# Loads of a macaron block: large ones on one queue, bands made on the core, a bias spread by a matmul

## The chip, the cores and the metric

The kernel runs on the 8 cores of one Trainium2 chip, one program on all of them, each with its own part of the sequence. The metric is the device time of the slowest core in microseconds. On TensorE (PE) matmuls run, on VectorE (DVE) and ScalarE (ACT) the elementwise work, on GpSimd (POOL) some of it; SyncE (SP) and ScalarE issue the DMAs.

## The reference

A block of three residual steps over x of 2048 rows and 128 channels: half a mixture-of-experts feed-forward, local attention, half a feed-forward again, each on a layer norm.

```python
def ffn(x, gate_w, w1, w2, w3):                 # 8 experts, 64 hidden, top 2
    scores = softmax(x @ gate_w)
    scale = scores where among the top 2, else 0
    xs = scale.T[:, :, None] * x
    h = silu(xs @ w1) * (xs @ w3)
    return (h @ w2).sum(over experts)

def attention(x, in_proj_w, in_proj_b, out_w, out_b):   # 16 heads of 8 channels
    q, k, v = split(x @ in_proj_w.T + in_proj_b)
    scores = q k^T / sqrt(8), -inf where |i - j| > 64
    return softmax(scores) v @ out_w.T + out_b

x = x + 0.5 * ffn(layernorm(x), ...)
x = x + attention(layernorm(x), ...)
x = x + 0.5 * ffn(layernorm(x), ...)
```

## The kernel before, in words

Each core owns 256 rows, in two tiles of 128 (INNER and OUTER), and computes the first feed-forward also for a third tile, HALO, which holds the 64 rows on either side that its attention windows reach. The program is written engine by engine: five functions, one for each queue, in which the order of the instructions is the order of the code, and semaphores (`wait_ge`, `then_inc`) join the engines. Nothing plans it at run time.

The loads are issued at the start, before anything else, on two queues. SP (lines 323 to 328) issues x of the two own tiles, x of the halo, the first half of w1, the first half of w3, w2, and the bands. ACT (lines 689 to 693) issues `small` (router weights and a row of expert numbers), the second halves of w1 and w3, `w[:, EH:]` (the four attention matrices, three bias columns and a mask), and the output bias, which one DMA spreads over 128 partitions. The bands are a bf16 array of 128 rows by 2 x 192 keys that holds 0 where a query may see a key and -1e38 where not; the host makes them, per core, since the outermost cores have no neighbour on one side. VectorE reads them in `extremes` (line 605), for the attention scores.

TensorE begins with nine filler matmuls (`idle`, line 831) on constants, transposes the two centred own tiles (797), computes their router logits (801, eight columns), transposes the halo tile, runs three fillers, waits for w1, and computes `up` (805) of INNER and OUTER, the halo's logits, `up3` (810) with w3, the halo's `up`, then the transposes of the hidden tiles (819) and `down` with w2 (825). VectorE makes the statistics of the own tiles (402, 406), centres them (420), does the halo's statistics when its x is there, takes the top 8 of the logits (425), centres the halo tile between the two, and builds the gate scales; the first product with them is `gated` (468), which reads `up` from PSUM. ScalarE copies transposed tiles from PSUM (697) and takes the exponentials (702). GpSimd makes the identity (364, 366), two constants (368, 369), the rstd of the own tiles (373) and of the halo (339), products of gates (348), the halo's marks (355), and near the end of the attention's start `x1b`, x1 plus the output bias (394).

Of the kernel before, what the change touches and what calls it, by code (L numbers as in the profile page):

```python
# [20 lines left out]
ALU = mybir.AluOpType  # L21
# [3 lines left out]
T, C = 2048, 128  # L25
P = 128
# [37 lines left out]
def allocate(nc, ctx):  # L64
    m = Shared()

    def sb(name, shape, dt=F32):
        return ctx.enter_context(nc.sbuf_tensor(name, shape, dt))

    def sem(name):  # L70
        return ctx.enter_context(nc.semaphore(name))


    m.x0 = sb("x0", [P, TILES, C])
    m.x1 = sb("x1", [P, TILES, C])
    m.x1b = sb("x1b", [P, OWN_TILES, C])
    m.x2 = sb("x2", [P, OWN_TILES, C])
    m.x3 = sb("x3", [P, OWN_TILES, C])

    m.small = sb("small", [C, 2 * E])  # L80
    m.gate, m.iota = m.small[:, 0:E], m.small[:, E:2 * E]
    m.ident = sb("ident", [P, P])[:]
    m.w13 = sb("w13", [C, 2 * EH])
    m.w1, m.w3 = m.w13[:, 0:EH], m.w13[:, EH:2 * EH]
    m.w = sb("w", [P, 2 * EH + 3 + GROUP])
    m.w2 = m.w[:, 0:EH].rearrange("p (n c) -> p n c", n=NCH)
    m.wq, m.wk, m.wv, m.wo = (m.w[:, EH + i * C:EH + (i + 1) * C] for i in range(4))
    m.bq, m.bk, m.bv = (m.w[:, 2 * EH + i:2 * EH + i + 1] for i in range(3))
    m.mine = m.w[:, 2 * EH + 3:]
    m.bo = sb("bo", [P, C])  # L90
    m.bands = sb("bands", [P, OWN_TILES, KEYS], BF16)
    m.mhalf = sb("mhalf", [P, OWN_TILES])

    m.in_x = sem("in_x")
    m.in_x_rest = sem("in_x_rest")
    m.in_small = sem("in_small")
    m.in_w1 = sem("in_w1")
    m.in_w3 = sem("in_w3")
    m.in_w2 = sem("in_w2")
    m.in_wa = sem("in_wa")  # L100
    m.in_bo = sem("in_bo")
    m.in_bands = sem("in_bands")
    m.mhalf_set = sem("mhalf_set")
    m.ones_set = sem("ones_set")
    m.ident_set = sem("ident_set")
    m.psum = ctx.enter_context(nc.psum_tensor("psum", [P, 8, 512], F32))
    return m
# [149 lines left out]
def psum_map(m, f1, n1, n2, f2, n3, j, a):  # L257

    bank = [m.psum[:, i, :] for i in range(8)]
    n1.xnT_ps = [bank[i][:, 0:P] for i in (2, 3, 6)]  # L260
    f1.logits = [bank[i][:, 0:E] for i in (4, 5, 7)]
    f1.a = [bank[i] for i in (0, 1, 6)]
    f1.b = [bank[i] for i in (2, 3, 7)]
    f1.hT_ps = [[bank[i][:, 0:2 * P] for i in pair] for pair in ((0, 1), (2, 3), (6, 7))]
    f1.y_ps = [bank[i][:, 0:C] for i in (4, 5, 6)]
    n2.xnT_ps = [bank[i][:, 0:P] for i in (0, 1, 7)]
    j.q_ps = [bank[i][:, 0:P] for i in (4, 5)]
    j.k_ps = [bank[i][:, 0:P] for i in (0, 1, 7)]
    j.v_ps = [bank[5][:, 0:6 * BLOCK], bank[7][:, P:P + 4 * BLOCK]]
    m.idle_ps = [bank[7], bank[3], bank[6]]  # L270

    a.score = [bank[0], bank[1], bank[2], bank[3]]
    a.pT_ps = [bank[4][:, 0:3 * P], bank[5][:, 0:3 * P]]
    a.ot_ps = bank[6][:, 0:2 * P]
    a.ox = bank[7][:, 0:2 * P]
    a.oT_ps = bank[7][:, 0:P]
    a.pj = bank[7][:, 0:C]

    n3.xnT_ps = [bank[i][:, 0:P] for i in (0, 2)]
    f2.logits = [bank[i][:, 0:E] for i in (1, 3)]  # L280
    f2.a = [bank[i] for i in (0, 2)]
    f2.b = [bank[i] for i in (1, 5)]
    f2.hT_ps = [[bank[i][:, 0:2 * P] for i in pair] for pair in ((0, 1), (2, 5))]
    f2.y_ps = [bank[i][:, 0:C] for i in (0, 2)]
# [36 lines left out]
def sync_program(nc, sp, d, m, j, a, f2):  # L321

    sp.dma_start(m.x0[:, INNER:HALO], d.x[:, INNER:HALO]).then_inc(m.in_x, 16)
    sp.dma_start(m.x0[:, HALO], d.x[:, HALO]).then_inc(m.in_x_rest, 16)
    sp.dma_start(m.w1[:, LOWER], d.w13[:, LOWER]).then_inc(m.in_w1, 16)
    sp.dma_start(m.w3[:, LOWER], d.w13[:, EH:EH + EH // 2]).then_inc(m.in_w3, 16)
    sp.dma_start(m.w[:, 0:EH], d.w[:, 0:EH]).then_inc(m.in_w2, 16)
    sp.dma_start(m.bands[:], d.bands).then_inc(m.in_bands, 16)

    for t in range(OWN_TILES):  # L330
        sp.wait_ge(f2.s_y, t + 1)
        sp.dma_start(d.out[t * P:(t + 1) * P, :], m.x3[:, t, :]).then_inc(a.s_out, 16)
    sp.wait_ge(a.s_out, 16 * OWN_TILES)


def gpsimd_program(nc, pool, m, n1, f1, n2, j, a, n3, f2):
    def rstd(n, t):
        pool.wait_ge(n.s_ve, t + 1)
        nc.gpsimd.tensor_tensor(n.rstd[:, t, :], n.ve[:, t, :], m.mhalf[:, 0:1], ALU.pow).then_inc(n.s_rstd, 1)  # L339

    def uv(f, t):
        pool.wait_ge(f.s_u, t + 1)
        pool.wait_ge(f.s_v, t + 1)
        nc.gpsimd.tensor_tensor(f.uv[:, t, :], f.u[:, t, :], f.v[:, t, :], ALU.mult).then_inc(f.s_uv[t], 2)
# [24 lines left out]
    nc.gpsimd.memset(j.v[:], 1.0).then_inc(j.s_ones, 1)

    pool.wait_ge(m.mhalf_set, 1)
    pool.wait_ge(n1.s_ve, OWN_TILES)
    nc.gpsimd.tensor_tensor(n1.rstd[:, INNER:HALO, 0], n1.ve[:, INNER:HALO, 0], m.mhalf[:], ALU.pow
                            ).then_inc(n1.s_rstd, OWN_TILES)
    rstd(n1, HALO)
    scaled_twice(f1, INNER)
    scaled_twice(f1, OUTER)
    marked(n1, f1, HALO)
    rstd(n2, INNER)
    scaled_twice(f1, HALO)  # L380
    rstd(n2, OUTER)

    pool.wait_ge(j.s_k, 3)
    nc.gpsimd.tensor_copy(j.k[:, OUTER, :, 0:2, :], j.k[:, INNER, :, 0:2, :]).then_inc(j.s_k_shared, 1)

    pool.wait_ge(j.s_q, 1)
    nc.gpsimd.tensor_tensor(j.qm[:, OUTER], j.q[:].unsqueeze(1).broadcast_to([C, GROUP, P]),
                            m.mine.unsqueeze(2).broadcast_to([C, GROUP, P]), ALU.mult).then_inc(j.s_qm[OUTER], 1)
    rstd(n2, HALO)

    pool.wait_ge(m.in_bo, 16)
    for t in range(OWN_TILES):
        pool.wait_ge(f1.s_y, t + 1)
        nc.gpsimd.tensor_tensor(m.x1b[:, t, :], m.x1[:, t, :], m.bo[:], ALU.add).then_inc(a.s_x1b, 1)

    rstd(n3, 0)
    rstd(n3, 1)


def vector_program(nc, dve, m, n1, f1, n2, j, a, n3, f2):  # L400
# [286 lines left out]

def scalar_program(nc, act, d, m, n1, f1, n2, j, a, n3, f2):
    act.dma_start(m.small[:], d.small).then_inc(m.in_small, 16)
    act.dma_start(m.w1[:, UPPER], d.w13[:, UPPER]).then_inc(m.in_w1, 16)  # L690
    act.dma_start(m.w3[:, UPPER], d.w13[:, EH + EH // 2:]).then_inc(m.in_w3, 16)
    act.dma_start(m.w[:, EH:], d.w[:, EH:]).then_inc(m.in_wa, 16)
    act.dma_start(m.bo[:], d.bo.partition_broadcast(P)).then_inc(m.in_bo, 16)

    def transposed(n, out, t):
        act.wait_ge(n.s_xnT_ps, t + 1)
# [25 lines left out]
    transposed(n1, f1.xnT[:, HALO, :], HALO)  # L722
    exponentials(n1, f1, INNER)
    exponentials(n1, f1, OUTER)
    tanh(f1, INNER)
    tanh(f1, OUTER)
    exponentials(n1, f1, HALO)
# [66 lines left out]
def tensor_program(nc, pe, m, n1, f1, n2, j, a, n3, f2):  # L794
# [44 lines left out]
    pe.wait_ge(m.in_small, 16)  # L839
    logits(n1, f1, INNER)  # L840
    logits(n1, f1, OUTER)
    transpose(n1, HALO)
    idle(IDLE_LOAD, 0)
    pe.wait_ge(m.in_w1, 32)
    up(f1, INNER)
    up(f1, OUTER)
    logits(n1, f1, HALO)
    pe.wait_ge(m.in_w3, 32)
    up3(f1, INNER)
    up3(f1, OUTER)  # L850
    up(f1, HALO)
# [268 lines left out]
```

## Time and profile before

| What | us |
|---|---|
| median of 3 runs | 67.45 |
| lowest and highest | 65.42 and 67.66 |
| the profiled execution | 65.26 |
| its slowest core, first to last instruction | 63.5 |
| busy PE, DVE, ACT, POOL on that core | 53.6, 42.6, 29.7, 13.3 |
| moved by DMA | 1.66 MB in all, nearly all of it in the first 10 us |

How to read it: the profiled execution's time is its slowest core's span and 1.76 us around it. Busy time is that in which an engine executes; for PE, matmuls are pipelined. "PE L805" is an instruction of TensorE from line 805; PEld is TensorE's load of the stationary operand, SPq and ACTq are the sequencers that issue DMAs. An arrow in brackets names what ended the idle time before an instruction.

### The profile page before, as it was taken

To read this page: it belongs to the slowest core of one execution; us is meant where nothing else is said; L and a number is where in the kernel's file an instruction comes from. 1 tells how busy PE (TensorE), PEld (TensorE's weight loads), DVE (VectorE), ACT (ScalarE), POOL (GpSimd) and SP (SyncE) were. 2 spreads that over 40 slices of the span, in tenths; PEclk is the share of its full clock that TensorE was granted. 3 is DMA by queue.
4 is the path that set the end of the run, shared out by engine and by line. 5 is a ranking of instruction groups with operands and counts; after the bars stand their busy time and mean duration, and the time that the engine had idled before them with its cause. 6 is when DMAs were issued, how large, how long until landed. Compare 5 with 4: busy or idle time off the path is not lost.

```text
span 63.5 us, 1680 instructions; the slowest of 8 cores (61.3 to 63.5 us)
## 1 busy us (share of the span) xinstructions
PE 53.6 (84%) x627; PEld 32.6 (51%) x627; DVE 42.6 (67%) x185; ACT 29.7 (47%) x84; POOL 13.3 (21%) x26
## 2 busy tenths in 40 slices
PE   4998999988999585997997999696497599998840
PEld 1346444427664453974665576364454363555530
DVE  0074825999596629969953999748646679989410
ACT  0073501804454139978964968849041152063400
POOL 5213301984178071008000000000300003000000
PEclk9999999999999999999999999999999999999999
DMA  0698650000000000000000000000000000000011
GB/s 0 140 245 194 170 146 0 0 0 0 0 5 0 0 10 0 0 5 0 0 10 0 0 0 10 0 0 10 0 0 0 0 15 0 0 0 0 0 41 41
DMA packets 1880, 1.66 MB, mean 26 GB/s; under 512 B 336, under 2 KB 1616, under 8 KB 1872
## 3 DMA queue, kind: packets, MB, share of 16 engines
q1 hardware_dynamic: 1152, 0.95, 5.6%
q10 hardware_dynamic: 720, 0.60, 4.5%
q8 instruction: 5, 0.08, 0.5%
q14 instruction: 3, 0.02, 0.1%
HBM read 1.42 MB, written 0.13 MB: 24 GB/s over the span
## 4 chain that ended last, share of the span: by engine, by line
PE 55%; DVE 29%; issue 6%; ACT 3%; POOL 2%; DVEq 0%
PE psum L831 9%; PE psum L916 9%; PE psum L902 6%; PE psum L825 5%; PE psum L805 4%; PE psum L938 4%; PE psum L945 4%; DVE a_sc L605 3%; PE psum L819 3%; PE psum L797 3%; PE psum L960 2%; DVE n_bnst L402 2%; DVE f_u L468 2%; DVE f_g L501 2%; DVE f_v L473 2%
## 5 line engine op out<-in xcount | busy, mean ns | idle before, releaser
L754 ACT ACTIVATE a_pr<-a_sc,a_mx 128x192 f32<-128x192 f32 x32 | 12.7, 446 | 3.8 <-DVE a_mx L605 3.8
L605 DVE CUSTOM_DVE_ANT_0 a_sc<-psum,bands 128x192 f32<-128x192 f32 x32 | 9.5, 354 | 4.7 <-PE psum L902 4.6
L831 PE MATMUL psum<-const-bfloat16-1.0 128*128 128x512 bf16 x33 | 11.4, 471 | 0.8 <-PEq L1097 0.8
L339 POOL TENSOR_TENSOR n_rstd<-n_ve,mhalf 128x1 f32<-128x1 f32 x6 | 3.8, 641 | 31.8 <-DVE n_ve L410 31.7
L916 PE MATMUL psum<-ident,a_pr 128*128 128x128 f32 x48 | 7.0, 280 | 0.1
L805 PE MATMUL psum<-w,f_xnT 128*128 128x512 f32 (+1 forms) x12 | 6.2, 622 | 0.0
L902 PE MATMUL psum<-k,qm 32*64 32x192 f32 x128 | 4.7, 346 | 1.7 <-DVE a_mx L605 1.0
L916 PEld LDWEIGHTS psum<-ident,a_pr 128*128 128x128 f32 x48 | 5.1, 140 | 1.8 <-issue 1.1
L712 ACT ACTIVATE f_hT<-psum 128x256 f32<-128x256 f32 x10 | 3.4, 382 | 5.2 <-PE psum L819 5.1
L831 PEld LDWEIGHTS psum<-const-bfloat16-1.0 128*128 128x128 bf16 x33 | 3.8, 117 | 3.9 <-issue 3.0
L825 PE MATMUL psum<-w,f_hT 128*128 128x128 f32 x40 | 5.5, 281 | 0.2 <-ACT f_hT L712 0.2
L825 PEld LDWEIGHTS psum<-w,f_hT 128*128 128x128 f32 x40 | 4.9, 191 | 1.6 <-ACT f_hT L712 0.9
L707 ACT ACTIVATE f_th<-f_u 128x512 f32<-128x512 f32 x5 | 3.2, 630 | 4.9 <-DVE f_u L468 4.9
L402 DVE BATCH_NORM_STATS2 n_bnst<-x 128x6 f32<-128x128 f32 x8 | 2.3, 292 | 4.5 <-DMA x<-in_x 4.3
L810 PE MATMUL psum<-w,f_xnT 128*128 128x512 f32 (+1 forms) x12 | 5.2, 529 | 0.0
L468 DVE TENSOR_TENSOR f_u<-psum,f_sc 128x512 f32<-128x512 f32 x5 | 3.5, 692 | 2.2 <-PE psum L805 1.5
L612 DVE COPY a_pT<-psum 128x384 f32<-128x384 f32 x8 | 4.4, 554 | 0.4 <-PE psum L916 0.4
L759 ACT ACTIVATE a_pT<-psum 128x384 f32<-128x384 f32 x8 | 3.8, 476 | 1.9 <-PE psum L916 1.9
L797 PE MATMUL psum<-ident,n_xn 128*128 128x128 f32 x8 | 2.6, 352 | 1.8 <-DVE n_xn L420 1.3
L819 PE MATMUL psum<-ident,f_h 128*128 128x128 f32 x20 | 3.4, 287 | 0.8 <-DVE f_h L487 0.6
L348 POOL TENSOR_TENSOR f_uu<-f_u,f_sc 128x512 f32<-128x512 f32 x3 | 3.1, 1053 | 3.4 <-DVE f_u L468 3.4
L819 PEld LDWEIGHTS psum<-ident,f_h 128*128 128x128 f32 x20 | 2.2, 141 | 3.1 <-DVE f_h L508 1.3
(76 smaller groups left out, 79.6 us busy)
## 6 DMA issues: line engine op xcount, KB each, us to landing
w<-in_w ACTq DMA_DIRECT2D x1, 259.5 KB, 6.6
w<-in_w ACTq DMA_DIRECT2D x2, 128.0 KB, 3.5
w<-in_w SPq DMA_DIRECT2D x2, 128.0 KB, 5.0
w<-in_w SPq DMA_DIRECT2D x1, 256.0 KB, 6.6
x<-in_x SPq DMA_DIRECT2D x1, 128.0 KB, 2.4
out<-x SPq DMA_DIRECT2D x2, 64.0 KB, 1.6
bands<-in_bands SPq DMA_DIRECT2D x1, 96.0 KB, 6.6
x<-in_x SPq DMA_DIRECT2D x1, 64.0 KB, 4.2
```

The lines of the kernel that those rows point to most:

```text
L468: nc.vector.tensor_tensor(by_expert(f.u[:, t, :]), by_expert(f.a[t]), f.sc[:, t, :].unsqueeze(2).broadcast_to([P, E, FH]), ALU.mult).then_ ...
L605: nc.vector.tensor_tensor_reduce(out=a.sc[:, pair, at], in0=a.score[i][:, 0:KEYS], in1=m.bands[:, head // H, :], scale=-HD ** -0.5, scalar ...
L612: nc.vector.tensor_copy(a.pT[:, pair, :], a.pT_ps[pair % 2]).then_inc(a.s_pT[0], 1)
L754: nc.scalar.activation(a.pr[:, pair, e * KEYS:(e + 1) * KEYS], a.sc[:, pair, e * KEYS:(e + 1) * KEYS], ACT.Exp, bias=a.mx[:, head:head + 1 ...
L797: nc.tensor.transpose(n.xnT_ps[t], n.xn[:, t, :], m.ident).then_inc(n.s_xnT_ps, 1)
L805: last = nc.tensor.matmul(f.a[t][:, half], f.xnT[:, t, :], m.w1[:, half], start=True, stop=True)
L810: last = nc.tensor.matmul(f.b[t][:, half], f.xnT[:, t, :], m.w3[:, half], start=True, stop=True)
L819: last = nc.tensor.transpose(f.hT_ps[t][i][:, c * P:(c + 1) * P], f.h[:, t, chunk], m.ident)
L825: last = nc.tensor.matmul(f.y_ps[t], f.hT[:, t, c, :], m.w2[:, c, :], start=(c == 0), stop=(c == NCH - 1))
L831: nc.tensor.matmul(m.idle_ps[bank][:, 0:columns], nc.const_aps.tensor(1.0, [P, P], BF16), nc.const_aps.tensor(1.0, [P, columns], BF16), st ...
L902: last = nc.tensor.matmul(a.score[i][block, 0:KEYS], j.qm[rows, t, member, block], j.k[rows, t, b].rearrange("c n k -> c (n k)"), start=Tr ...
L916: last = nc.tensor.transpose(a.pT_ps[pair % 2][:, n * P:(n + 1) * P], a.pr[:, pair, n * P:(n + 1) * P], m.ident)
```

## The change

The large loads all go on SP's queue in the order x own, w1 whole, w3 whole, w2, attention weights. ACT's queue carries `small`, x of the halo and the output bias as one row of 128 numbers. `small` is one column wider: it carries, per core, -1e38 for the rows whose outer keys do not exist.

The bands are no longer loaded. GpSimd clears them and sets the forbidden entries by four affine selections (`kept`), and adds the edge column to the last 64 keys of the outer tile.

The output bias is spread by a matmul of a row of ones with the row, into a PSUM bank that the second `up` uses next; ScalarE copies it to SBUF, and the second `up` waits for that copy. The PSUM slot and these semaphores are new.

```diff
@@ allocate, psum_map
-    m.small = sb("small", [C, 2 * E])
+    m.small = sb("small", [C, 2 * E + 1])
+    m.bo_row = sb("bo_row", [1, C])
+    m.bo_ps = bank[1][:, 0:C]
@@ sync_program
     sp.dma_start(m.x0[:, INNER:HALO], d.x[:, INNER:HALO]).then_inc(m.in_x, 16)
-    sp.dma_start(m.x0[:, HALO], d.x[:, HALO]).then_inc(m.in_x_rest, 16)
-    sp.dma_start(m.w1[:, LOWER], d.w13[:, LOWER]).then_inc(m.in_w1, 16)
-    sp.dma_start(m.w3[:, LOWER], d.w13[:, EH:EH + EH // 2]).then_inc(m.in_w3, 16)
+    sp.dma_start(m.w1, d.w13[:, 0:EH]).then_inc(m.in_w1, 16)
+    sp.dma_start(m.w3, d.w13[:, EH:]).then_inc(m.in_w3, 16)
     sp.dma_start(m.w[:, 0:EH], d.w[:, 0:EH]).then_inc(m.in_w2, 16)
-    sp.dma_start(m.bands[:], d.bands).then_inc(m.in_bands, 16)
+    sp.dma_start(m.w[:, EH:], d.w[:, EH:]).then_inc(m.in_wa, 16)
@@ gpsimd_program
     nc.gpsimd.memset(j.v[:], 1.0).then_inc(j.s_ones, 1)
+    nc.gpsimd.memset(m.bands[:], 0.0).then_inc(m.bands_clear, 1)
+
+    by_block = m.bands.rearrange("p t (n k) -> p (t n) k", n=3)
+
+    def kept(places, step, base, channel, fill):
+        there = by_block[:, places, :]
+        nc.gpsimd.affine_select(there, there, [[0, 2], [step, BLOCK]], ALU.is_ge, fill, base=base,
+                                channel_multiplier=channel).then_inc(m.bands_cut, 1)
+
+    after, before = slice(1, 6, 4), slice(2, 4)
+    pool.wait_ge(m.bands_clear, 1)
+    kept(after, 1, 0, -1, BIG)
+    kept(before, -1, 0, 1, BIG)
+    pool.wait_ge(m.bands_cut, 1)
+    kept(after, 1, BLOCK - 1, -1, 0.0)
+    pool.wait_ge(m.bands_cut, 2)
+    kept(before, 1, BLOCK, -1, BIG)
     pool.wait_ge(m.mhalf_set, 1)
     pool.wait_ge(n1.s_ve, OWN_TILES)
@@ after the two rstd
     rstd(n1, HALO)
+    pool.wait_ge(m.in_small, 16)
+    pool.wait_ge(m.bands_cut, 4)
+    edges = m.bands[:, OUTER, 2 * BLOCK:]
+    nc.gpsimd.tensor_scalar(edges, edges, m.edge, None, ALU.add).then_inc(m.bands_set, 1)
     scaled_twice(f1, INNER)
@@ before x1b
-    pool.wait_ge(m.in_bo, 16)
+    pool.wait_ge(m.bo_set, 1)
@@ vector_program
-    dve.wait_ge(m.in_bands, 16)
+    dve.wait_ge(m.bands_set, 1)
@@ scalar_program
     act.dma_start(m.small[:], d.small).then_inc(m.in_small, 16)
-    act.dma_start(m.w1[:, UPPER], d.w13[:, UPPER]).then_inc(m.in_w1, 16)
-    act.dma_start(m.w3[:, UPPER], d.w13[:, EH + EH // 2:]).then_inc(m.in_w3, 16)
-    act.dma_start(m.w[:, EH:], d.w[:, EH:]).then_inc(m.in_wa, 16)
-    act.dma_start(m.bo[:], d.bo.partition_broadcast(P)).then_inc(m.in_bo, 16)
+    act.dma_start(m.x0[:, HALO], d.x[:, HALO]).then_inc(m.in_x_rest, 16)
+    act.dma_start(m.bo_row[:], d.bo).then_inc(m.in_bo, 16)
@@
     exponentials(n1, f1, OUTER)
+    act.wait_ge(m.bo_ps_set, 1)
+    nc.scalar.activation(m.bo[:], m.bo_ps, ACT.Copy).then_inc(m.bo_set, 1)
     tanh(f1, INNER)
@@ tensor_program
     logits(n1, f1, OUTER)
+    pe.wait_ge(m.in_bo, 16)
+    pe.wait_ge(j.s_ones, 1)
+    ones = j.v[0:1].rearrange("p n h d -> p (n h d)")[:, 0:P]
+    nc.tensor.matmul(m.bo_ps, ones, m.bo_row[:], start=True, stop=True).then_inc(m.bo_ps_set, 1)
     transpose(n1, HALO)
     idle(IDLE_LOAD, 0)
-    pe.wait_ge(m.in_w1, 32)
+    pe.wait_ge(m.in_w1, 16)
     up(f1, INNER)
+    pe.wait_ge(m.bo_set, 1)
     up(f1, OUTER)
     logits(n1, f1, HALO)
-    pe.wait_ge(m.in_w3, 32)
+    pe.wait_ge(m.in_w3, 16)
```

## Rows read from the trace of the kernel before

**Rows 1.** The view of all cores: span and mean granted clock.
```profile
core 4: 62.0 us, clock 1.000
core 5: 61.3 us, clock 1.000
...
core 7: 63.5 us, clock 1.000
```

**Rows 2.** The timeline of core 7, start: start us, duration us, what, its count.
```profile
0.83 4.00 PE L831 MATMUL psum<-const-bfloat16-1.0 128*128 128x512 bf16 x9 [0.83 <-PEq L1097]
...
5.50 0.99 PE L801 MATMUL psum<-small,f_xnT 128*128 128x8 f32 x4 [0.24 <-ACT f_xnT L697]
...
6.59 0.48 PE L797 MATMUL psum<-ident,n_xn 128*128 128x128 f32 x1
...
6.81 0.16 DVE L519 SCALAR_TENSOR_TENSOR f_nmax<-f_top,n_rstd 128x2 f32<-128x2 f32 x1
6.86 1.49 PE L831 MATMUL psum<-const-bfloat16-1.0 128*128 128x512 bf16 x3
...
7.11 0.28 ACT L697 ACTIVATE f_xnT<-psum 128x128 f32<-128x128 f32 x1 [1.53 <-PE psum L797]
...
7.86 0.21 ACT L702 ACTIVATION_READ_ACCUMULATOR f_ex<-psum,f_nmax,n_rstd 128x1 f32 x1
...
8.14 2.83 PE L805 MATMUL psum<-w,f_xnT 128*128 128x512 f32 x4
...
10.10 0.69 DVE L468 TENSOR_TENSOR f_u<-psum,f_sc 128x512 f32<-128x512 f32 x1 [1.50 <-PE psum L805]
```

**Rows 3.** The timeline of core 0, the same stretch.
```profile
5.50 0.58 PE L801 MATMUL psum<-small,f_xnT 128*128 128x8 f32 x4 [0.30 <-ACT f_xnT L697]
...
7.21 1.88 PE L805 MATMUL psum<-w,f_xnT 128*128 128x512 f32 x4
...
8.35 0.69 DVE L468 TENSOR_TENSOR f_u<-psum,f_sc 128x512 f32<-128x512 f32 x1
```

**Rows 4.** The timeline of core 4: its first `up`.
```profile
7.46 1.98 PE L805 MATMUL psum<-w,f_xnT 128*128 128x512 f32 x4 [0.27 <-DMA w<-in_w]
```

**Rows 5.** The timeline of core 7: first uses of the later loads.
```profile
14.98 1.13 PE L825 MATMUL psum<-w,f_hT 128*128 128x128 f32 x8 [0.24 <-ACT f_hT L712]
...
19.33 0.43 PE L865 MATMUL psum<-xnT,w 128*128 128x128 f32 x2
...
23.43 0.36 DVE L605 CUSTOM_DVE_ANT_0 a_sc<-psum,bands 128x192 f32<-128x192 f32 x1 [1.71 <-PE psum L902]
```

**Rows 6.** ACT's third issue (timeline), then the view of issues: size, us to landing.
```profile
1.71 0.45 ACTq L691 DMA_DIRECT2D w<-in_w  x1
...
bands<-in_bands SPq DMA_DIRECT2D x1, 96.0 KB, 6.6
x<-in_x SPq DMA_DIRECT2D x1, 64.0 KB, 4.2
bo<-in_bo ACTq DMA_DIRECT2D x1, 64.0 KB, 6.8
small<-in_small ACTq DMA_DIRECT2D x1, 8.0 KB, 2.6
```

**Rows 7.** A window of core 7: stretch, busy of each engine, DMA share, GB/s.
```profile
1.00:5.00 4.00, 4.00 (x11) 1.50 (x9) 1.16 (x7) 1.28 (x1) 1.42 (x4) 1.00 0.72 163
```

**Rows 8.** The timeline of core 7: GpSimd.
```profile
1.07 0.29 POOL L366 TENSOR_SCALAR_AFFINE_SELECT ident<-ident 128x128 f32<-128x128 f32 x1
...
1.35 0.70 POOL L369 MEMSET v<- 128x720 f32 x1
...
4.55 0.72 POOL L373 TENSOR_TENSOR n_rstd<-n_ve,mhalf 128x2 f32<-128x2 f32 x1 [2.50 <-DVE n_ve L514]
...
10.87 2.04 POOL L348 TENSOR_TENSOR f_uu<-f_u,f_sc 128x512 f32<-128x512 f32 x2 [2.92 <-DVE f_u L468]
...
12.89 1.03 POOL L355 TENSOR_SCALAR f_each<-small,f_topi 128x8 f32<-128x8 f32 x2
```

More of the change, by code:

```diff
@@ L78, in allocate @@
     m.x3 = sb("x3", [P, OWN_TILES, C])
-    m.small = sb("small", [C, 2 * E])
-    m.gate, m.iota = m.small[:, 0:E], m.small[:, E:2 * E]
+    m.small = sb("small", [C, 2 * E + 1])
+    m.gate, m.iota, m.edge = m.small[:, 0:E], m.small[:, E:2 * E], m.small[:, 2 * E:2 * E + 1]
     m.ident = sb("ident", [P, P])[:]
@@ L101, in allocate @@
     m.in_bo = sem("in_bo")
-    m.in_bands = sem("in_bands")
+    m.bands_clear = sem("bands_clear")
+    m.bands_cut = sem("bands_cut")
+    m.bands_set = sem("bands_set")
+    m.bo_ps_set = sem("bo_ps_set")
+    m.bo_set = sem("bo_set")
     m.mhalf_set = sem("mhalf_set")
@@ L1046 @@
     import concourse.bacc as _bacc
-    import ml_dtypes
     from concourse.bass_utils import run_bass_kernel_spmd as _run
-    bf16 = ml_dtypes.bfloat16
     w1, w3 = (np.transpose(w, (1, 0, 2)).reshape(C, EH) for w in (L0_ffn_w1, L0_ffn_w3))
@@ L1066 @@
                             half - HALO_WIDTH, OWN + half]).reshape(TILES, 2, BLOCK)
-    def seen(a, b):
-        return np.abs(np.reshape(a, (-1, 1)) - np.reshape(b, (1, -1))) <= HALO_WIDTH
-    bands = np.stack([np.concatenate([seen(place[INNER, b], place[(INNER, OUTER, INNER), (b, b, 1 - b)])
-                                      for b in range(2)], axis=0),
-                      np.concatenate([seen(place[OUTER, b], place[:, b]) for b in range(2)], axis=0)], axis=1)
     common = {
-        "small": np.concatenate([L0_ffn_gate_w, iota], axis=1),
         "w13": np.concatenate([w1, w3], axis=1),
@@ L1079 @@
                             axis=1),
-        "bo": np.asarray(L0_attn_out_b),
+        "bo": np.reshape(L0_attn_out_b, (1, C)),
     }
@@ L1088 @@
         tiles = x[core * OWN + HALO_WIDTH + place.reshape(TILES, P)]
-        reach = bands.copy()
+        edge = np.zeros((2, BLOCK, 1), np.float32)
         if core == 0:
-            reach[0:BLOCK, OUTER, 2 * BLOCK:] = False
+            edge[0] = BIG
         if core == CORES - 1:
-            reach[BLOCK:, OUTER, 2 * BLOCK:] = False
+            edge[1] = BIG
         in_maps.append({**common, "x": np.ascontiguousarray(np.transpose(tiles, (1, 0, 2))),
-                        "bands": np.where(reach, 0.0, BIG).astype(bf16)})
+                        "small": np.concatenate([L0_ffn_gate_w, iota, edge.reshape(P, 1)], axis=1)})
     nc = _bacc.Bacc("TRN2", target_bir_lowering=False, num_devices=CORES)
@@ L1108 @@
     d.bo = dram("bo")
-    d.bands = dram("bands")
     d.out = nc.dram_tensor("out_0", (OWN, C), F32, kind="ExternalOutput").ap()
```

## The prediction

> **What bounds the kernel now.** I read the spans of all cores first, because the metric is the slowest one. Six cores end between 61.3 and 62.0 us, core 7 takes 63.5 [rows 1], and core 6 is its like: what separates core 7 from the six is worth 1.5 us, more than any wait for a transfer in this trace. So I laid the timelines of core 7 and core 0 side by side over the first 11 us, the only stretch that the change touches. Both start with nine filler matmuls. The four small logits matmuls then take 0.99 us on core 7 and 0.58 on core 0, and the four instructions of the first two `up` products start at 8.14 and 7.21 and take 2.83 and 1.88 [rows 2, 3]. A filler of 512 columns costs 4.00 / 9 = 0.44 us at the start of core 7 and still 1.49 / 3 = 0.50 at 6.86 [rows 2]: the array is on its 1.2 GHz level there, 512 / 1.2 = 0.43 us. An `up` instruction has 512 f32 columns; core 0 does it in 1.88 / 4 = 0.47 us [rows 3]. The last filler on core 7 is done at 6.86 + 1.49 = 8.35; VectorE, idle for 1.50 us, gets the first `up`, two instructions, at 10.10 [rows 2], so these take 0.85 each, and the whole four end at 8.14 + 2.83 = 10.97, as two slow and two fast ones would (8.35 + 1.70 + 0.94 = 10.99). So core 7's clock rises near 10.05 and core 0's ahead of its logits; the clock column, 1.00 for both, doesn't tell it, the durations do. VectorE's first gate product comes at 10.10 against 8.35 [rows 2, 3]: that is the difference between the cores.
>
> Are the loads late? On core 7 nothing waits for a weight: `up` stands right behind the fillers. On core 4 the wait exists and is 0.27 us [rows 4]. Behind it w2, the attention weights and the bands are first used at 14.98, 19.33 and 23.43 [rows 5]. The start is bound by TensorE and the short chain of x, statistics, transpose and logits, not by bandwidth.
>
> **The change part by part, against the profiled execution (65.26 us: the span of 63.5 and 1.76 around it).** The median shown, 67.45, is 2.2 above that execution; the lowest, 65.42, agrees with it. I forecast an execution of the kind profiled.
>
> *Loads.* The bytes fall by some 160 KB, the bands and the spread bias [rows 6], of which nothing is ahead of a weight in need. In the 4 us from 1.00 the engines moved 163 x 4 = 652 KB [rows 7]. w1 now has 128 + 256 + 64 + 8 = 456 KB in front of or beside it: at that rate moved at 1.0 + 456/163 = 3.8, near 4.3 as the rate starts low, landed by 5. Whether one queue alone moves as much as two no row shows. The lower end is half, 82 GB/s: w1 at 6.6, w3 at 9.7, w2 at 12.8, the rest at 16.0. Uses: `up` at 7.21 and 8.35, w3 behind the four `up` instructions at 9.09 on core 0 (7.21 + 1.88) and 10.97 on core 7, w2 at 14.98 and attention at 19.33 on core 7. At half rate w3 is late by 0.6 on core 0, which has 1.5 in hand, and nothing is late on core 7; the upper end, all in time, gains core 4's 0.27, on a core that isn't the slowest. 0 in the metric at both ends; I take the full rate. x's halo tile moves to ACT's queue, second there as it was on SP's, and landed 4.2 after its issue [rows 6]; earlier helps nobody, since VectorE centres that tile only behind the first logits' maximum, which waits for TensorE. 0. ACT and SP issue two loads and one load fewer; ACT's first work waits for TensorE's transposes. 0.
>
> *Bands on GpSimd.* A clear and four selections of 128 elements a row, behind the last old memset (1.35 + 0.70 = 2.05). The selection of 128 elements takes 0.29, the memset of 720 elements 0.70, and GpSimd's next instruction waited 2.50 us for VectorE and starts at 4.55 [rows 8]. So 0.4 + 4 x 0.3 = 1.6, done near 3.7: hidden, with 0.8 to spare. The upper end is a selection as dear as a multiply of 512 elements, 2.04 / 2 = 1.02 [rows 8]: done at 6.5, rstd 0.72 later at 7.3 instead of 5.3, past its first use at 6.81 by 0.5 [rows 2]. Core 7's VectorE has 1.50 of idle before the first product, and on a core of 62.0 it would show as 62.5. 0 at both ends. The addition of the edge column stands between the halo's rstd and the first multiply, before which GpSimd was idle for 2.92 us; an instruction of that form costs 1.03 / 2 = 0.5 [rows 8]. 0, up to 2.9. Nobody needs the bands before 23.43.
>
> *The bias as one row.* TensorE gets one f32 matmul of 128 columns. Such a product is two instructions, as the keys' projection, 0.43 us from the first's start to the second's end [rows 5]; what it takes of the array is a quarter of the 512-column `up` of two instructions, 0.94 / 4 = 0.24 at the high level and 1.70 / 4 = 0.43 at the low one, with a little for the new stationary operand 0.48. It stands between the logits, which end at 6.49 on core 7 (5.50 + 0.99), and the halo transpose at 6.59 [rows 2]: 0.10 of idle takes part of it, and transpose, fillers and `up` go back by 0.38. If the clock rises at the same 10.05 and not with the work, the last 0.38 of slow work are done in 0.19, and VectorE's product comes 0.2 later. I take that value, since core 0 and core 7 did the same nine fillers and rose over 4 us apart: the rise doesn't follow the work count. If it did, the cost is 0.4; if it came earlier, there is a gain (rival A). On core 0 the logits end at 6.08 at the high level; at most 0.24 is added, against 1.5 in hand. ACT's copy of the spread bias costs 0.28, as its copy of a transposed tile, and stands behind the second exponential, which ends at 8.07 on core 7 [rows 2]: set by 8.4, while the second `up` starts only at 10.05. GpSimd's x1b comes much later. 0.
>
> The Trainium skill, *TensorE: Matmul & The Clock Gate*, Part 1, says that the array starts throttled, that activity releases it, and that the point varies from run to run. Taken alone, more matmul work in that thin stretch could only help; by it the +0.2 would be rival A's gain.
>
> The sum: 65.26 + 0.2 + 0 for all else = **65.5 us**.
>
> **Rivals.** *A: all cores rise early.* The slow core has only eight-column logits and one transpose from 4.8 to 6.9, and the new matmul puts 128 columns there. For: two cores of eight missed the early rise, so little may tip them, and it may fall otherwise in any execution. Against: core 7 ran fillers from 6.86 on and rose only at 10.05. The slowest core becomes like core 4, 62.0, with 0.1 for the matmul: 62.1 + 1.76 = 63.9.
>
> *B, slower: the bias row comes late.* TensorE's queue now waits for a load of 0.5 KB ahead of the halo transpose, and the fillers and all `up` products stand behind it. It is ACT's third issue, and the third was at 1.71 before [rows 6]. ACT's first load took 2.6 us, x's halo 4.2, the old bias 6.8 [rows 6]: it lands between 4.3 and 8.5. I take 5.4, just behind the halo tile. It decides from 6.1 on. Landing at 7.2 makes 0.7 of idle on core 7 (from 6.49), and the array idles ahead of the fillers, so that the slow stretch may last another 1.5, the same distance as between core 7 and the others: 65.26 + 0.7 + 1.5 = 67.5.
>
> *C: one queue is slow,* at half the rate or somewhat above. w3 holds core 0's kind up to 62.6, core 7 not at all: still 65.5. It would speak in the landings and not in the time. *D: the order changes nothing and the matmul fits too*: 65.3, the sum with nothing added.
>
> **How the numbers follow.** The forecast with C and D 0.67, and their own range is 65.0 to 66.0; A 0.18; B 0.15. 2% is 1.3 us, about what a measurement of this kernel can tell from no change. A's 63.9 is 2.1% below, so a little of A counts as the same: faster 0.17; B is 3.4% above: slower 0.15; same 0.68. The range takes in A down to 63.8 and B up to 67.7, which also holds the runs shown (65.42 to 67.66).
>
> **What would show it.** Right: w1 lands by 5 or 6 and no core's `up` waits for a load; GpSimd's own rstd starts as before; a two-instruction matmul stands behind the logits; the slowest core is one with logits near 1 us, its first gate product near 10.3. Wrong: TensorE waiting for the bias row; the rstd of the own tiles starting past 5; all eight cores within 0.7 us of each other; or a second `up` that waits for ACT's copy on the slowest core.

## The result, and the profile after

The changed kernel takes 67.79 us in the median of 10 runs (67.33 to 68.06), the kernel before in the same comparison 65.52 (65.17 to 67.66). The ratio is 1.0366, 95% interval 1.0324 to 1.0407: slower by 3.7%. The forecast was 65.5, no change, with 63.8 to 67.7 as its range; the median lies just outside, and the sign is that of rival B, though not by B's mechanism. The profiled execution took 67.11 us, a little less than any of the ten; its span is 65.4 and 1.7 lie around it. Medians here and below take in executions in which the cores of a die were held up; ratios leave these out, which is why the two need not agree.

The view of all cores, to be read against [rows 1]: span and mean granted clock.

```profile
core 0: 65.2 us, clock 0.974
core 1: 62.1 us, clock 1.000
core 2: 63.7 us, clock 1.000
core 3: 65.4 us, clock 0.974
core 4: 62.0 us, clock 1.000
core 5: 65.0 us, clock 0.974
core 6: 62.0 us, clock 1.000
core 7: 65.2 us, clock 0.974
```

There are now three kinds of core. The fast ones (1, 4, 6) end at 62.0 to 62.1 as before. Core 2 is of the kind of the old core 7, with logits of 0.99 us and a late rise of the clock, and ends at 63.7 against 63.5; this text calls such cores late-clock cores. Four cores, one of each neighbouring pair, end at 65.0 to 65.4: a new kind. The timeline of one of them, core 3 (start us, duration us, what; in brackets the idle time ahead of it and what ended it):

```profile
2.55 1.03 POOL L381 TENSOR_SCALAR_AFFINE_SELECT bands<-bands 128x128 bf16<-128x128 bf16 x4
...
4.88 0.71 POOL L395 TENSOR_TENSOR n_rstd<-n_ve,mhalf 128x2 f32<-128x2 f32 x1 [1.30 <-DVE n_ve L540]
...
5.50 0.67 PE L827 MATMUL psum<-small,f_xnT 128*128 128x8 f32 x4 [0.25 <-ACT f_xnT L721]
6.97 0.48 PE L871 MATMUL psum<-bo_row,v 1*128 1x128 f32 x2 [0.80 <-DMA bo_row<-in_bo]
7.68 0.29 DVE L428 BATCH_NORM_STATS2 n_bnst<-x 128x6 f32<-128x128 f32 x1 [2.98 <-DMA x<-in_x]
...
8.57 0.33 PE L823 MATMUL psum<-ident,n_xn 128*128 128x128 f32 x1 [1.12 <-DVE n_xn L446]
...
8.74 1.13 PE L857 MATMUL psum<-const-bfloat16-1.0 128*128 128x512 bf16 x3
...
9.66 3.30 PE L831 MATMUL psum<-w,f_xnT 128*128 128x512 f32 x4
...
11.61 0.69 DVE L494 TENSOR_TENSOR f_u<-psum,f_sc 128x512 f32<-128x512 f32 x1 [1.18 <-PE psum L831]
```

VectorE stood idle for 2.98 us until x of the halo landed at 7.66. On the slowest core of before, core 7, it waited 1.11 and started at 5.48, and had 0.19 us left over ahead of the first logits' maximum:

```profile
5.48 0.29 DVE L402 BATCH_NORM_STATS2 n_bnst<-x 128x6 f32<-128x128 f32 x1 [1.11 <-DMA x<-in_x]
...
6.18 0.17 DVE L425 MAX8 f_top<-psum 128x8 f32<-128x8 f32 x1 [0.19 <-PE psum L801]
```

The halo's statistics, the centring, the halo transpose, the fillers and `up` follow from that: the transpose at 8.57 against 6.59, the first gate product at 11.61 against 10.10 [rows 2]. TensorE waited twice on the way, 0.80 us for the bias row and 1.12 for the centred tile. GpSimd's bands are done at 3.6 and its own rstd still waits 1.30 us for VectorE [rows 8]: they cost nothing. The chain that ended last begins with this load; the second and third line are the two pieces behind it:

```profile
1.23 6.43 DMA x<-in_x
7.66 0.02 issue
7.68 0.30 DVE n_bnst L428
```

Then the clock. Windows of core 3 (stretch, length, busy us of PE, PEld, DVE, ACT and POOL, then granted clock, DMA share, GB/s):

```profile
6.00:8.00 2.00, 0.66 (x4) 0.38 (x3) 0.29 (x1) 0.00 (x0) 0.00 (x0) 1.00 0.85 316
8.00:10.00 2.00, 1.43 (x5) 1.03 (x6) 1.62 (x13) 1.06 (x6) 0.72 (x2) 0.78 0.09 34
10.00:12.00 2.00, 2.00 (x3) 0.67 (x2) 0.78 (x3) 0.07 (x1) 0.28 (x1) 0.50 0.00 0
12.00:14.00 2.00, 2.00 (x7) 1.06 (x6) 1.40 (x6) 0.90 (x2) 1.27 (x2) 0.87 0.00 0
```

TensorE reached its 2.4 GHz level in the logits (0.67 us, between 0.58 and the late-clock cores' 0.99), was busy 0.66 of 2 us while the tile was missing, and `up` then ran at 0.50, the 1.2 GHz level: 3.30 us for what takes 1.88 on core 0 of before [rows 3]. So the wait was paid as idle time and, by 1.4 us more, as slow work.

And the load itself. Issue and landing of w1 (L330, SP's second) and of the halo tile (L716, ACT's second) on core 3:

```profile
L330 SPq DMA_DIRECT2D w<-in_w x1: 423/423/423, 1.2 to 1.2; - x1
DMA to landing us min/median/max: 6.2/6.2/6.2
```
```profile
L716 ACTq DMA_DIRECT2D x<-in_x x1: 442/442/442, 1.2 to 1.2; - x1
DMA to landing us min/median/max: 6.4/6.4/6.4
```

64 KB land with 256 KB, both issued at 1.23. On all eight cores the tile lands 0.2 to 0.6 us behind w1, be it early (4.3 and 4.5 us from issue to landing on core 4) or late. The Trainium skill, *DMA: Bandwidth & Descriptors*, under "Queues, rings and completion order", says that each DMA engine takes turns between the queues that have work for it, packet by packet. These landings agree: the tile has 128 rows of 512 B, w1 has 128 rows of 2 KB; if the engines take as many rows of the one as of the other, both are through together. That is an argument from the landings; no run shows the turns themselves. Why the whole lands at 5.5 on one core and at 7.5 on another is seen in the rates from 3 to 4 us, here of cores 3 and 4:

```profile
3.00:4.00 1.00, 1.00 (x4) 0.36 (x3) 0.46 (x3) 0.62 (x1) 0.58 (x3) 1.00 1.18 42
...
3.00:4.00 1.00, 1.00 (x4) 0.36 (x3) 0.94 (x6) 0.57 (x1) 0.58 (x3) 1.00 1.22 222
```

The DMA share is nearly the same, 1.18 and 1.22, the bytes are 42 and 222 GB/s. In the profiled execution one core of each neighbouring pair (0, 3, 5, 7) had 25 to 59 GB/s there, the others 178 to 222.

### The profile page after: what moved, and what is told of

It is laid out like the page before. It is cut to its first block, busy times and chain, and to the rows that moved or that the text cites. A ratio compares the mean times of both kernels' runs of the same rounds, so it can differ in the third digit from the quotient of the medians.

```text
span 65.4 us, 1693 instructions; the slowest of 8 cores (62.0 to 65.4 us)
## 1 busy us (share of the span) xinstructions
PE 53.7 (82%) x629; PEld 32.4 (50%) x629; DVE 42.4 (65%) x185; ACT 30.0 (46%) x85; POOL 15.2 (23%) x32
## 4 chain that ended last, share of the span: by engine, by line
PE 46%; DVE 29%; DMA 10%; issue 6%; ACT 2%; POOL 2%; ACTq 1%; DVEq 0%
DMA x<-in_x 10%; PE psum L947 8%; PE psum L933 6%; PE psum L851 5%; PE psum L831 5%; PE psum L969 4%; PE psum L976 4%; DVE a_sc L631 3%; DVE n_bnst L428 3%; PE psum L845 3%; PE psum L991 2%; DVE f_u L494 2%; PE psum L857 2%; DVE f_g L527 2%; PE psum L823 2%
## 5 line engine op out<-in xcount | busy, mean ns | idle before, releaser
L831 PE MATMUL psum<-w,f_xnT 128*128 128x512 f32 (+1 forms) x12 | 6.7, 665 | 0.0
L836 PE MATMUL psum<-w,f_xnT 128*128 128x512 f32 (+1 forms) x12 | 5.2, 529 | 0.0
L721 ACT ACTIVATE f_xnT<-psum 128x128 f32<-128x128 f32 x5 | 1.3, 276 | 6.0 <-PE psum L823 6.0
```

The lines of the kernel that those rows point to most:

```text
L831: last = nc.tensor.matmul(f.a[t][:, half], f.xnT[:, t, :], m.w1[:, half], start=True, stop=True)
L836: last = nc.tensor.matmul(f.b[t][:, half], f.xnT[:, t, :], m.w3[:, half], start=True, stop=True)
```

## The experiments

The names: those with a_ start from the changed kernel, those with b_ from the kernel before. The runs came in four comparisons, each on one chip with its own runs of the kernel before (medians 65.54, 66.43, 65.59 and 65.53).

**The halo tile back on SP's queue (a_halo_sp)**

```diff
     sp.dma_start(m.x0[:, INNER:HALO], ...)
+    sp.dma_start(m.x0[:, HALO], d.x[:, HALO]).then_inc(m.in_x_rest, 16)
     sp.dma_start(m.w1, d.w13[:, 0:EH])
-    act.dma_start(m.x0[:, HALO], d.x[:, HALO]).then_inc(m.in_x_rest, 16)
```

> The changed kernel with one load moved back: x of the halo second on SP's queue, ahead of w1, and no longer on ACT's. Theory T (the halo tile shares the engines with w1, w3, w2 and the attention weights, lands at 7.5 us on the cores whose reads are served late, TensorE idles 1.8 us behind it and then runs at half clock): the halo tile lands by 5.5 on every core, no granted clock below 1.00, time 65.5 (65.0 to 66.0). Rival R1 (TensorE's wait for the bias row, which lands as late as the halo tile): the wait stays near 0.8 us on some cores, time 66.5 to 67.5. Rival R2 (four full-width loads on one queue bring w1 late): up waits for w1, time above 66.5.

Measured: 66.53 (65.59 to 66.61, 4 runs), ratio 1.009 (0.987 to 1.032). VectorE starts the halo's statistics between 4.05 and 4.79 on every core, and no core has that 3 us wait. But the median did not reach 65.5, and two cores have a granted clock below 1.00 (0.973 on core 6, whose `up` waits for w1 and then runs slowly, 3.54 us); the interval takes in no change as well as 3%. The slowest cores are of the late-clock kind, with the bias's matmul in front of the transpose, and on four cores `up` waits 0.3 to 1.6 us for w1. So T holds for the tile, and something else may be left.

**The halo tile moved in the kernel before (b_halo_act)**

```diff
-    sp.dma_start(m.x0[:, HALO], d.x[:, HALO]).then_inc(m.in_x_rest, 16)
     act.dma_start(m.small[:], d.small)
+    act.dma_start(m.x0[:, HALO], d.x[:, HALO]).then_inc(m.in_x_rest, 16)
     act.dma_start(m.w1[:, UPPER], d.w13[:, UPPER])
```

> The kernel before with one load moved: x of the halo second on ACT's queue, behind small and ahead of ACT's halves of w1 and w3. Nothing of bands, bias or the whole loads. Theory T: the halo tile loses its place behind x own on the same queue; here only 128 KB loads compete with it in place of 256 KB ones, so it lands between 5.5 and 7 on the late cores, time 65.8 to 67. Rivals R1 and R2: 65.5, since neither bias row nor whole loads are there.

Measured: 65.43 (65.15 to 66.65, 4 runs), ratio 0.999 (0.987 to 1.011). The tile's statistics start between 4.8 and 5.8, later than before by some 0.5 us and in time. The price of 65.8 to 67 was wrong: changing the queue alone costs nothing that these runs can tell. What a wide load opposite does is tried below.

**Fillers while TensorE waits (a_fill)**

```diff
+    idle(8, 0)
     transpose(n1, HALO)
```

> The changed kernel with eight more filler matmuls ahead of the halo transpose, so that TensorE works while it waits. Theory T with the clock as part of the loss: the halo tile still lands at 7.5 on some cores, but their clock stays 1.00; the first gate product near 10.3 instead of 11.6; time 66.2 to 66.6 against 67.8. Were the loss the wait alone, without the clock: no gain, 67.8.

Measured: 68.95 (68.26 to 69.31, 4 runs), ratio 1.050 (1.035 to 1.066). Slower, not faster. Core 1 in its timeline:

```profile
7.21 0.48 PE L871 MATMUL psum<-bo_row,v 1*128 1x128 f32 x2 [1.13 <-DMA bo_row<-in_bo]
7.63 2.65 PE L857 MATMUL psum<-const-bfloat16-1.0 128*128 128x512 bf16 x8
...
10.07 0.42 PE L823 MATMUL psum<-ident,n_xn 128*128 128x128 f32 x1
```

The idle time lies partly ahead of the bias matmul, which the fillers don't cover, and eight of them stand in the queue until 10.07 although the tile's statistics were done at 8.36. The slow work did go: `up` takes 1.88 to 2.17 us on all eight cores, where it took 2.50 to 3.30 on the four of the changed kernel. But the fillers cost more than that gave back. How much of the loss is wait and how much clock the run doesn't tell; it shows that fillers of a fixed number are dear where the wait is not of a fixed length.

**The bias alone (b_bias)**

The kernel before with the change's row, matmul, copy and waits, the row second on ACT's queue.

> The kernel before with the output bias alone changed: one row, second on ACT's queue, spread by the matmul behind the logits, copied by ScalarE, with the second up waiting for the copy. Theory T: as before or up to 0.3 us more, 65.5 to 65.8. Rival R1: the row lands late and TensorE waits: 66.5 or more.

Measured: 66.52 (65.58 to 66.60, 4 runs), ratio 1.012 (0.995 to 1.029): the interval doesn't part it from no change, the trace says more. Core 4, a late-clock core:

```profile
5.50 0.99 PE L807 MATMUL psum<-small,f_xnT 128*128 128x8 f32 x4 [0.24 <-ACT f_xnT L701]
6.43 0.79 PE L851 MATMUL psum<-bo_row,v 1*128 1x128 f32 x2
7.15 0.47 PE L803 MATMUL psum<-ident,n_xn 128*128 128x128 f32 x1
7.42 1.49 PE L837 MATMUL psum<-const-bfloat16-1.0 128*128 128x512 bf16 x3
...
8.70 3.62 PE L811 MATMUL psum<-w,f_xnT 128*128 128x512 f32 x4
10.65 0.69 DVE L472 TENSOR_TENSOR f_u<-psum,f_sc 128x512 f32<-128x512 f32 x1 [1.50 <-PE psum L811]
```

Against [rows 2] the transpose is 0.56 later and `up` starts at 8.70, not 8.14, and all four of its instructions are slow, 3.62 us against 2.83: the clock rises past 12 instead of at 10.05. Three cores are like that and end at 64.8 or 64.9; before, that kind ended at 63.5. A core of 64.6 to 64.9 us whose clock column reads 1.000 stands in three of the four executions here and in one of the 58 of the kernel before in the four comparisons. The late rise doesn't come every time: core 2 of the changed kernel, with the same slow logits and the same matmul, took 2.48 us for its `up`, and its first gate product came at 10.36. Nothing waits for the row. So R1's wait isn't it, and my own price of 0.2 was too low for such cores.

**The bias by DMA again (a_nobias)**

```diff
     act.dma_start(m.x0[:, HALO], ...)
-    act.dma_start(m.bo_row[:], d.bo).then_inc(m.in_bo, 16)
+    act.dma_start(m.bo[:], d.bo.partition_broadcast(P)).then_inc(m.in_bo, 16)
```
and the matmul, the copy and their waits taken out.

> The changed kernel with the output bias as in the kernel before: spread by a DMA of 64 KB, third on ACT's queue; no row, no matmul, no copy, no waits for them. x of the halo stays on ACT's queue beside the whole loads on SP's. Theory T2 (two losses: the halo tile, which lands together with the whole w1 because the engines take turns between the queues, and the bias's matmul and copy on cores with a late clock): the halo tile still lands at 7.4 or later on some cores and holds TensorE; time 66.5 to 67.5, less than 67.8 by the bias's part. Were the bias the whole loss: 65.5.

Measured: 68.38 (67.98 to 69.54, 7 runs), ratio 1.041 (1.033 to 1.050). The loss is not smaller without the matmul. The halo's statistics start as late as 8.52; in the changed kernel the latest was 7.68.

**The same with the halo tile on SP (a_halo_nobias)**

> The changed kernel with x of the halo second on SP's queue and the output bias as in the kernel before. What is left of the change is the whole loads in one queue and the bands made by GpSimd. Theory T2: both losses are gone, 65.0 to 65.6, slow cores' first gate product at 10.1. Rival R2 (one queue for the weights is slow): up waits for w1 on several cores, 65.8 or more. Rival R4 (the one-row load stalls the other loads between 3 and 5 us): bytes moved between 3 and 5 us rise from some 10 to 150 GB/s to 150 or more on all cores against the version with the row.

Measured: 67.89 (67.21 to 68.21, 6 runs), ratio 1.036 (1.025 to 1.047). T2 and R4 both fell; R2's wait is there on two cores, 2.16 and 0.94 us for w1. The view of issues on core 1 (what, queue, count, KB, us to landing):

```profile
w<-in_w SPq DMA_DIRECT2D x3, 256.0 KB, 8.6
...
bo<-in_bo ACTq DMA_DIRECT2D x1, 64.0 KB, 7.9
x<-in_x SPq DMA_DIRECT2D x1, 64.0 KB, 6.8
```

The tile, second on its queue, lands 6.8 us after its issue on this core (3.2 to 6.8 on the eight), and the rates from 3 to 5 us are 0 to 98 GB/s on all cores. The bias spread over 128 partitions is the second load of ACT's queue here and the third in a_nobias; in the kernel before it was the last of five. The two runs with "nobias" thus brought a disturbance of their own, and I replaced them by a_late below.

**One more load of a row (b_row_load)**

```diff
     act.dma_start(m.small[:], d.small)
+    act.dma_start(m.bo_row[:], d.bo.partition_broadcast(1)).then_inc(m.in_row, 16)
```

> The kernel before with one load of 0.5 KB more, the bias as one row, second on ACT's queue; nothing uses it, the bias is spread by DMA as before. Rival R4 (a one-row load stalls the other loads for about 1 us): the rate between 3 and 5 us falls to 100 GB/s or less on all cores, up waits for w1, time 66 or more. Theory T2 (the bias costs by TensorE's work and waits, not by its load): 65.5, rates as before.

Measured: 65.75 (65.19 to 66.92, 12 runs), ratio 1.0035 (0.9974 to 1.0096). The rates from 3 to 4 us are 7 to 94 GB/s, so R4 was right about these and wrong about the time; the halo tile lands early all the same, `up` waits 0.3 to 0.8 us for w1 on four cores, and the time hardly moves. A low rate in that microsecond is neither the row's alone nor dear by itself: a_late_halo_sp below has 14 to 39 GB/s there without a row on ACT's queue, and takes 65.40.

**w1 and w3 in halves (a_w1_halves)**

```diff
-    sp.dma_start(m.w1, d.w13[:, 0:EH]).then_inc(m.in_w1, 16)
-    sp.dma_start(m.w3, d.w13[:, EH:]).then_inc(m.in_w3, 16)
+    sp.dma_start(m.w1[:, LOWER], d.w13[:, LOWER]).then_inc(m.in_w1, 16)
+    sp.dma_start(m.w1[:, UPPER], d.w13[:, UPPER]).then_inc(m.in_w1, 16)
+    sp.dma_start(m.w3[:, LOWER], d.w13[:, EH:EH + EH // 2]).then_inc(m.in_w3, 16)
+    sp.dma_start(m.w3[:, UPPER], d.w13[:, EH + EH // 2:]).then_inc(m.in_w3, 16)
```

> The changed kernel with w1 and w3 each loaded in two halves of 1 KB a row, four loads on SP's queue in the same order; x of the halo stays on ACT's, the bias row too. Theory T2 with turns between the queues, one descriptor each: the halo tile's 8 descriptors an engine are through with the first half of w1 and not with the whole, so it lands about 1 us earlier on the late cores, near 6.5; time 66.5 to 67.2. Were it the bytes on SP's queue that count, and not the size of a descriptor: no change, 67.8.

Measured: 66.52 (65.66 to 67.65, 6 runs), ratio 1.014 (0.996 to 1.033). The same bytes in the same order on the same queue, and the halo's statistics start between 4.25 and 5.88 on all cores, where the forecast had the landing near 6.5. The slowest two have slow logits, the bias matmul and an `up` of 3.62 us, 64.7 and 64.8, as in b_bias; a core of 64.6 to 64.9 us at a clock column of 1.000 is in five of the six executions. Halving a load makes its rows narrower and its bytes fewer at once; no run parts the two.

**The bias off the start (a_late)**

```diff
     sp.dma_start(m.w[:, EH:], ...)
+    sp.dma_start(m.bo_row[:], d.bo).then_inc(m.in_bo, 16)
-    idle(2, 1)
+    idle(1, 1)
+    pe.wait_ge(m.in_bo, 16)
+    ... the bias matmul, now into bank 2
     transpose(n2, INNER)
```
with the old load, matmul and copy taken out of the start, the new copy behind ScalarE's copy of that transpose, and the wait for it at the first scores.

> The changed kernel with the bias's row, matmul and copy moved off the start: the row is SP's last load, the matmul takes the place of one filler ahead of the second norm's transpose, the copy follows ScalarE's copy of that transpose, and only the first scores wait for it. The whole loads on SP's queue and x of the halo on ACT's stay. Theory T3 (two losses, the late halo tile by the wide loads, about 1.3 us, and the bias's matmul on the cores with a late clock, about 1.0): the halo tile still lands past 7 on some cores; 66.5 to 67.0. Were the halo tile the whole loss: 67.8.

Measured: 67.71 (67.16 to 68.04, 7 runs); no interval, as the kernel before scattered in that comparison (median 65.59). Taking the bias's work out of the start gives nothing back (67.79 with it), so the late halo tile accounts for the whole loss of the change, and T3's sum is wrong. The likely reason, which is argued and not tried, is that TensorE is idle on the cores that wait for the tile, and the bias's work fits in there.

**Both taken out (a_halves_late, a_halves_late2)**

a_w1_halves with the bias as in a_late.

> The changed kernel with both losses taken out: w1 and w3 in halves of 1 KB a row on SP's queue, and the bias's work moved off the start as in a_late. Order by need on one queue, bands by GpSimd and the bias by a matmul are all kept. Theory T3: 65.0 to 65.7, no more than the kernel before; slow cores' first gate product at 10.1. Rival (the bands on GpSimd or the single queue cost too): 66 or more.

> a_halves_late again, on the chip of the three below: w1 and w3 in halves, bias late. Theory T4 (the loss of the change is the wide loads' alone in company of the halo tile; the bias's work costs only where the halo tile is in time): 65.1 to 65.4, with little scatter, as before.

Measured: 65.21 (65.11 to 65.35, 6 runs) beside 65.59, and on another chip 65.23 (63.79 to 65.60, 6 runs) beside 65.53. No interval was formed for either; a gain of half a per cent can't be claimed. But order by need on one queue, bands by GpSimd and a spread row are all in it: none of them costs anything that these runs can tell. Of a_halves_late, core 3, w1's first and second half and the halo tile:

```profile
L330 SPq DMA_DIRECT2D w<-in_w x1: 418/418/418, 1.2 to 1.2; - x1
DMA to landing us min/median/max: 3.8/3.8/3.8
```
```profile
L331 SPq DMA_DIRECT2D w<-in_w x1: 422/422/422, 1.7 to 1.7; - x1
DMA to landing us min/median/max: 5.4/5.4/5.4
```
```profile
L719 ACTq DMA_DIRECT2D x<-in_x x1: 458/458/458, 1.2 to 1.2; - x1
DMA to landing us min/median/max: 4.0/4.0/4.0
```

The tile lands at 5.2, 0.2 behind the first half and 1.9 ahead of the second; on all eight cores it comes between the two. The second half lands at 7.1, hardly sooner than the whole w1 did (7.4): this core too was served slowly, 60 GB/s from 3 to 4 us, and what changed is only the tile's place among the loads.

**The bands alone (b_bands)**

> The kernel before with the bands alone changed: made by GpSimd, not loaded; the expert load is 4 bytes a row wider. All theories: no change, 65.3 to 65.7; GpSimd's own rstd starts where it did. Rival (GpSimd's selections hold up VectorE's statistics or the rstd): 66 or more.

Measured: 65.81 (65.17 to 67.70, 8 runs) beside 65.59, no interval. Four of the eight executions lie at 65.17 to 65.33. On core 4, GpSimd's own rstd follows VectorE, with 0.88 us to spare:

```profile
2.55 1.04 POOL L377 TENSOR_SCALAR_AFFINE_SELECT bands<-bands 128x128 bf16<-128x128 bf16 x4
4.48 0.72 POOL L392 TENSOR_TENSOR n_rstd<-n_ve,mhalf 128x2 f32<-128x2 f32 x1 [0.88 <-DVE n_ve L537]
```

**A filler ahead of the logits (b_gapfill, a_halves_late_gap)**

```diff
+    idle(1, 0)
     pe.wait_ge(m.in_small, 16)
     logits(n1, f1, INNER)
```

> The kernel before with one more filler matmul between the transposes of the own tiles and their logits. It asks what decides the slowest core. If TensorE's work in the stretch of 4.8 to 6.9 us decides whether the clock rises early, the cores with logits of 0.99 us become fewer and the time falls to 64 to 65.3. If it does not, the filler costs up to 0.2 us: 65.5 to 65.8.

> a_halves_late with one more filler matmul between the transposes of the own tiles and their logits. Alone, in the kernel before, that filler left no core with logits of 0.99 us in the profiled execution, and one execution at 64.0. If TensorE's work there decides the early rise: no core with slow logits in most executions, 63.8 to 64.5. If that was chance: 65.2 as without it.

Measured: 65.39 (64.00 to 68.58, 6 runs) beside 65.59, and 65.23 (63.86 to 68.54, 13 runs) beside 65.53. Three of the 13 executions took 63.9 to 64.4, with no core above 63 us and so, by its span, no late-clock core; a ratio from these three alone, 0.982 (0.976 to 0.988), says nothing of the version, whose median is that of the version without the filler. That version and the kernel before had such executions too, at 63.79 and 64.15. So the filler doesn't decide it, at best it shifts the odds; this stays open.

**Which wide load, and on which queue (a_w1_whole_late, a_late_halo_sp)**

The first is a_halves_late with w1 whole again; the second is a_late with the halo tile second on SP's queue.

> a_halves_late with w1 whole again and w3 in halves; x of the halo on ACT's queue. It asks which wide load holds the halo tile. If the queues take turns, one descriptor each, the tile lands together with w1: past 7 on some cores, 67.2 to 67.8. If it is the sum of wide loads: halfway, 66.2 to 66.8.

> a_late with x of the halo second on SP's queue, ahead of the whole w1. Theory T4: the halo tile lands by 5.5 everywhere; 65.2 to 66.2, the rest being waits of up for the whole w1 on some cores. Were the width of the loads harmful by itself, whatever the halo's queue: 67 or more.

Measured: 67.59 (67.23 to 67.82, 6 runs), ratio 1.035 (1.030 to 1.040); and 65.40 (65.18 to 65.72, 12 runs), ratio 1.0019 (0.9987 to 1.0051). Rejoining the two halves of w1 brings the whole loss back, here w1 and the tile on core 3:

```profile
L330 SPq DMA_DIRECT2D w<-in_w x1: 419/419/419, 1.2 to 1.2; - x1
DMA to landing us min/median/max: 6.0/6.0/6.0
```
```profile
L718 ACTq DMA_DIRECT2D x<-in_x x1: 459/459/459, 1.2 to 1.2; - x1
DMA to landing us min/median/max: 6.2/6.2/6.2
```

The first half of w3, issued behind w1 on the same queue, landed at 6.6 on this core, ahead of w1's 7.2, and ahead of it on seven of the eight: here the order of issue on a queue was not the order of landing, which turns between the queues don't explain. Putting the tile in front of the same whole loads on their queue takes it all away, though `up` now waits for w1 up to 0.5 us, as here on core 1:

```profile
4.56 0.28 DVE L430 BATCH_NORM_STATS2 n_bnst<-x 128x6 f32<-128x128 f32 x1
...
7.94 1.98 PE L831 MATMUL psum<-w,f_xnT 128*128 128x512 f32 x4 [0.45 <-DMA w<-in_w]
```

Neither the other queue (b_halo_act, 0.999) nor the whole loads (a_late_halo_sp, 1.002) cost alone; the two together (a_w1_whole_late) cost 3.5%.

## Why the prediction was wrong

*What bounds the kernel:* right for the kernel before, with the late clock of the slowest core and 10.10 as its first gate product; a_halves_late has that picture again. In the changed kernel the core of that kind has its gate product at 10.36, against 10.3 forecast, but it is not the slowest: a load bounds four others.

*Loads, the halo tile:* here the prediction failed. It said of the tile's move: landed 4.2 us after its issue, "earlier helps nobody", 0. Later wasn't priced at all. I counted the tile among the bytes beside w1 to date w1's landing, and never asked what w1 does to the tile. Measured: 6.2 to 6.4 us to landing on four cores, statistics at 7.5 to 7.7 where they started at 5.48, and the slowest span up by 1.9 us (63.5 to 65.4). In the table of loads the row to look at was x's 4.2 [rows 6] beside VectorE's wait for it, which was already 1.11 us on the slowest core, with 0.19 us to spare behind it: a load with hardly any slack left. What the term left out: on the other queue, opposite a whole w1, the tile lands behind w1.

*Loads, the lower bound:* half of the mean rate, 82 GB/s, was to date w1 at 6.6 on the worst core. It landed at 7.3 and 7.4 on cores 0 and 3, near 7 on 5 and 7: the bound held on no such core. It came from one core's window, core 7's, which was among the better served: 163 GB/s from 1 to 5 us, where core 3 in the same trace had 104. w3, w2 and the attention weights were late for nobody, as said.

*Bands:* right, at no cost. Done at 3.6 (3.7 forecast), the four selections in 1.03 us (1.2), the edge column 0.46 (0.5), its cover 1.30 us of idle left.

*Bias, +0.2:* the path was right, the term mis-sized, and its clock part failed in b_bias. There the matmul took 0.79 us (0.48 forecast) and the transpose came 0.56 later (0.38 forecast); the clock's rise was not where it had been, at 10.05, but past 12, so that late-clock cores end 1.3 us later (64.8 against 63.5). The median is 1.0 higher, though its interval takes in no change. Of the two cases named for the rise, fixed or moving with the work, neither fits these cores; on core 2 of the changed kernel, with a gate product at 10.36, the case taken does fit. That more work in the thin stretch could only help, the prediction's own inference, b_bias doesn't bear out: the extra matmul lay there and the rise came later. In the change itself the term is covered by the tile's wait (a_late 67.7 against 67.8).

*Rival B:* the row did come late, at 6.9 to 7.0 on three cores, and TensorE waited 0.7 to 1.1 us for it. The price of 67.5 was near the result, by luck: a_late, without that wait, takes as long. B had the right queue and the wrong load, and a chance of 0.15. *Rival A* did not occur. *C* was nearer than thought: from 1 to 5 us the loads came at 71 to 86 GB/s on four cores, about its half rate, yet at 162 to 173 on the others, so the one queue isn't slow by itself.

## What to carry to other kernels

A small load that the chain waits for belongs ahead of the large ones on their own queue, or opposite smaller ones: here 64 KB on the other queue landed behind 256 KB with rows of 2 KB, and in time beside halves of 128 KB with rows of 1 KB. Other sizes were not tried. When a load moves to another queue, date its landing on the worst-served core of the trace, not on the profiled one alone, and price it being later before it being earlier. Where TensorE is left waiting in the start, look whether the work behind the wait ran at the lower clock too: here that was another 1.4 us.

## What the runs showed of the hardware that I had not expected

- Of two loads issued together on the two queues, 128 rows of 512 B and 128 rows of 2 KB, the small one landed 0.1 to 0.6 us behind the large one on all 40 cores of the five profiled executions with this pair (the changed kernel, a_fill, a_nobias, a_late, a_w1_whole_late); with rows of 1 KB opposite it came between the first and the second half on all 24 cores of a_w1_halves, a_halves_late and a_halves_late2.
- One core of each neighbouring pair moved 25 to 59 GB/s from 3 to 4 us while the other moved 178 to 222, though the DMA share was no smaller (1.01 to 1.49 against 0.89 to 1.22). Which one it is changes from execution to execution (0, 3, 5, 7 in the changed kernel; 1, 3, 5, 7 in a_late, with 41 to 70 against 157 to 237). It isn't dear by itself: a_halves_late has 60 to 98 against 113 to 186 on its four pairs and no loss. That the pair shares a source is a guess; no run tried it.
- A bias of 512 B spread over 128 partitions by a DMA shows no cost as the last load of a queue (the kernel before, 65.53, beside a_halves_late2, 65.23, which does without it) and a large one as its second: a_halo_nobias, 1.036, differs from a_late_halo_sp, 1.002, only in how and where the bias is loaded and spread.
- The clock column read 1.00 on late-clock cores whose fillers came every 0.43 to 0.50 us, and 0.50 on cores whose clock had fallen after a wait; only the durations show both.
- Open: what decides on which cores the clock rises early. One matmul more in the thin stretch made the rise later on the three late-clock cores of b_bias and not on core 2 of the changed kernel, and a filler ahead of the logits left the median where it was.
